# One VectorE product for the scaled messages of both lanes in the first hyperbolic sweep

### What is the reference?

```python
def mobius_add(x, y):
    x2 = jnp.sum(x * x, axis=-1, keepdims=True)
    y2 = jnp.sum(y * y, axis=-1, keepdims=True)
    xy = jnp.sum(x * y, axis=-1, keepdims=True)
    num = (1.0 + 2.0 * xy + y2) * x + (1.0 - x2) * y
    den = 1.0 + 2.0 * xy + x2 * y2
    return num / jnp.maximum(den, EPS)
...
messages = mobius_add(x[src], -x[dst])

def body(out, em):
    m, idx = em
    return (out.at[idx].set(mobius_add(out[idx], m)), None)
total, _ = jax.lax.scan(body, jnp.zeros((n, d)), (messages, dst))
```

### What was edited?

In the first sweep alone, the loop over two lanes with one multiplication each is replaced by one multiplication of two tensors of 128 x 2 x 128 values. The first operand is the two messages, which lie 100 tiles apart in `edges`; the second is the scale of 128 x 2 values, each read 128 times. The second sweep, in a later stage, keeps `fold_scaled`.

```diff
+def every_column(x):
+    return x[:].rearrange("p (v o) -> p v o", o=1).broadcast_to([P, V, D])
+
 class Lanes:
...
+    def messages(self, t):
+        return self.edges[:, D:].rearrange("p (v t d) -> p v t d", v=V, d=D)[:, :, t, :]
...
-                    fch.link(fold_scaled(nc, b, lanes.message(t)))
+                    fch.link(nc.vector.tensor_tensor(b.scaled[:], lanes.messages(t), every_column(b.be2), ALU.mult))
                     fold_out(nc, b, before(t), lanes.swept(t)).then_inc(state_done, 1)
```

### Where does the old version spend its time?

How to read it: one execution, slowest core, us unless ns; L and a number is a source line. 1 busy time by engine, 2 the same in 40 slices (tenths; PEclk the granted TensorE clock), 3 DMA queues, 4 the chain that set the end, 5 groups by cost and what they waited for, 6 DMA issues and landing times. The chain is left out here.

```text
span 6161.2 us, 95096 instructions
## 1 busy us (share of the span) xinstructions
PE 3823.8 (62%) x17445; PEld 2440.7 (40%) x17457; DVE 4077.8 (66%) x15964; ACT 3160.3 (51%) x9373; POOL 2923.6 (47%) x2841
## 2 busy tenths in 40 slices
PE   8888403999978856999943467766100043465664
PEld 5535203999964533444421245544100011133332
DVE  7699625999979953222267677778588878544463
ACT  7736302555534633555567555555466655555453
POOL 0026575666643621222200367757777744653257
PEclk9999756999999965999965699888555565677787
DMA  7700011110100037333368789876222233311022
GB/s 262 243 1 1 17 50 36 31 30 30 31 21 1 1 128 230 92 91 91 92 230 294 254 280 287 284 223 186 89 76 75 74 119 106 113 44 36 19 76 69
DMA packets 487168, 679.63 MB, mean 110 GB/s; under 512 B 126008, under 2 KB 260842, under 8 KB 486996
## 3 DMA queue, kind: packets, MB, share of 16 engines
q1 hardware_dynamic: 394452, 529.96, 26.4%
q0 software_dynamic: 92544, 147.98, 8.7%
HBM read 363.70 MB, written 329.33 MB: 112 GB/s over the span
## 5 line engine op out<-in xcount | busy, mean ns | idle before, releaser
L1305 POOL DMA_INDIRECT edge_from_rows<-normed_stream,edge_twice x200 | 213.3, 1067 | 489.1 <-DVE edge_twice L1576 383.5
L1274 ACT ACTIVATE mlp_g<-mlp_psG,mlp_b 128x512 f32<-128x512 f32 x392 | 269.3, 687 | 333.4 <-PE mlp_psG L1250 333.0
L1289 DVE SCALAR_TENSOR_TENSOR mlp_u<-mlp_psU,mlp_b,mlp_t 128x512 f32<-128x512 f32 x98 | 73.6, 751 | 532.5 <-PE mlp_psU L1256 532.5
L1305 POOL DMA_INDIRECT mlp_attr_rows<-in_edge_attr,dst_edge x200 | 199.1, 996 | 469.2 <-DMA attr_sorted<-mlp_attr_rows 429.5
L1084 PE MATMUL attend_psM<-ident,attend_prod 128*128 128x128 f32 x3200 | 390.1, 275 | 0.8 <-DVE attend_prod L1006 0.8
L936 POOL DMA_INDIRECT attend_hs<-normed,attend_gidx x200 | 282.4, 1412 | 221.3 <-ACT attend_gidx L1018 185.7
L1084 PEld LDWEIGHTS attend_psM<-ident,attend_prod 128*128 128x128 f32 x3200 | 382.8, 192 | 3.7 <-DVE attend_prod L1006 1.4
L1250 PE MATMUL mlp_psG<-mlp_t,mlp_w 128*128 128x512 f32 x784 | 355.5, 596 | 14.0 <-ACT mlp_t L1268 14.0
L2397 PE MATMUL fold_psF<-dst_through,ones 128*128 128x1 f32 x2 | 0.6, 348 | 584.2 <-PEq L141 584.2
L1256 PE MATMUL mlp_psU<-mlp_g,mlp_w 128*128 128x512 f32 x784 | 352.3, 592 | 0.0
L1305 POOL DMA_INDIRECT edge_rows<-out,dst_other x200 | 201.8, 1009 | 229.2 <-DVE edge_moved L2592 177.1
(11 more groups left out here) (575 smaller groups left out, 13525.8 us busy)
## 6 DMA issues: line engine op xcount, KB each, us to landing
normed_stream<-norm_xh SPq DMA_DIRECT2D x98, 512.0 KB, 2.9
edge_xh<-normed_stream SPq DMA_DIRECT2D x196, 256.0 KB, 5.8
norm_xin<-in_x SPq DMA_DIRECT2D x194, 256.0 KB, 3.2
own_rows<-edge_rows SPq DMA_DIRECT2D x50, 512.0 KB
update_xh<-own_rows SPq DMA_DIRECT2D x50, 512.0 KB, 3.9
normed<-norm_h SPq DMA_DIRECT2D x98, 256.0 KB, 2.7
attended<-norm_y SPq DMA_DIRECT2D x98, 256.0 KB, 2.7
moments_y<-attended SPq DMA_DIRECT2D x98, 256.0 KB, 4.2
```

Source lines behind the costliest of these rows:

```text
L1274: nc.scalar.activation(g[:, u % 2, m, :], psG[m][:], ACT.Gelu, bias=b1[:, m:m + 1]).then_inc(G_sb, 1)
L1305: pool.indirect_dma_start(out=dst, out_offset=None, in_=table, in_offset=bass.IndirectOffsetOnAxis(ap=idx, axis=0), bounds_check=bound, oo ...
```

### How long did it take before?

| | us |
|---|---|
| median of 3 runs | 6168.8 |
| lowest and highest | 6163.86, 6179.82 |
| the profiled execution's own time | 6162.93 |
| its span in the trace | 6161.2 |
| VectorE busy in the span | 4077.8 (66%) |
| GpSimd busy in the span | 2923.6 (47%) |
| ScalarE busy in the span | 3160.3 (51%) |

### What was expected?

GpSimd's gathers, one every 1.30 us, were taken to bound the stage; VectorE's 7 to 10 us saving becomes waiting, except 4 x 0.1 = 0.4 us in the tail. Forecast 6168 us, no measurable change, range 6160 to 6178 us.

### Did it help?

Change in run time: +0.15%.

| | before | after |
|---|---|---|
| median, 20 runs each | 6163.05 us | 6174.55 us |
| lowest and highest | 6149.87, 6179.82 | 6162.73, 6181.65 |
| ratio after to before | | 1.0015 (95%: 1.0008 to 1.0022) |
| span of the profiled execution | 6161.2 us | 6166.8 us |

The change makes the kernel slower, by 0.15%: some 9 us by the ratio, with 5 to 14 inside the interval (0.0008 and 0.0022 of 6163), and 11.5 us by the two medians. It is small and it is clear of the spread.

The account below looks back on a forecast made before the run.

Parts of the forecast that it names:

- The pace: In the first hyperbolic sweep, gathers not VectorE set the pace: one every 1.30 us, 520 of the stage's 535 us.
- The saving: VectorE saves 0.07 to 0.1 us a fold, 7 to 10 us over 100 folds, nearly all becoming longer wait for rows.
- this tail: After the stage's last gather four folds are left, 0.1 us saved in each: 0.4 us, all that counts.
- The gathers' own length: Each gather of the stage stays 1.00 us busy, untouched by the stage's many two-input operations.
- the way to slower: The longer product keeps GpSimd from writing descriptors; attention-stage gathers take 1412 ns, these 1000; slower by over 0.3%: chance 0.04.
- The culprit: The new 128x256 product of each fold holds GpSimd back 0.41 us, 100 times: 6210 us; slower by over 0.3%: 0.04.
- The size: Whole kernel: 6168 us, range 6160 to 6178 us, no measurable change; chance within 0.3%: 0.93.

### Why was the prediction wrong?

**The pace (right).** The prediction said that the gathers set the pace of the stage, one every 1.30 us, and that VectorE waits for them. So it is in both kernels: GpSimd's idle time in the sweep is issue alone, before and after, but for 11.0 us at the stage's start.

**The saving (right for the scaling, half of it for the engine).** It gave VectorE 7 to 10 us less to do and said that nearly all would become a longer wait for the same rows. The scaling's own busy time fell by 9.1 us (51.6 to 42.5). But other operations of the fold became longer: a small `tensor_scalar` of 128x2 was held in 30 of 100 folds (up to 403 ns instead of 169), where it had been in 13, and its group took 23.5 us instead of 19.8. VectorE's whole busy time in the sweep fell by 4.7 us, from 436.2 to 431.6. Its wait for the squares grew by 9.9, from 55.3 to 65.2 us, which looks like the saving but isn't: 5.6 us of it are the longer sweep. From the last gather's start to the start of the fold's last operation it is 19.6 us where it was 19.8; the prediction gave this tail 0.4 us.

**The gathers' own length (wrong).** The main cause of the outcome is that the 400 gathers of the sweep became longer, 405.6 us of GpSimd's time instead of 400.1, at unchanged gaps, which is the 5.6 us between the two profiled spans. The prediction named a longer gather as the way to slower and set it aside with the words that "the many two-input operations in this stage leave the 1.00 us untouched". That step failed. Before, the mean gather was indeed 1000 ns, but the shortest and longest were 992 and 1117, and this spread, which was not looked at, came from those operations and from the old scalings. A VectorE operation with two tensors of 128x128 in SBUF stretches a gather only if it is under way at one moment, about 127 ns after the gather's start, and began some 80 ns or more ahead of the gather; then by up to 140 ns in these two traces. Before and after, one was under way there in half of the 400 gathers. But before, it had begun early enough in 31, and after, with the last two operations of each fold 59 ns earlier and its scaling no longer held at times, in 131. Gathers of over 1.33 us from start to start went from 19 to 71 in 400.

**The culprit (wrong).** The way to slower was put down to the new product, at 0.41 us for each of 100. The product stood over that moment in none of the 400 gathers. Those that stretch them are old and unchanged operations: the two that end a fold (old state times a number, plus the scaled message), the four that write a chunk's messages, and the dot products. With the sweep run four times over, the changed code took 7828.5 us and the old 7807.1; with the second input of the fold's end and of the messages moved to PSUM, and the product as it was, the changed code took 7809.1, and no gather was stretched by over 10 ns under the operations with the moved input. With the old two scalings kept and one small product of 128x2 left out of each fold instead, four passes took 7833.6. So less work on an engine with time to spare was enough for the loss.

**The size.** The predicted 6168 us and its range to 6178 were built on three runs of before with a median of 6168.8. Over 20 runs it is 6163.05, and 6174.55 after is 0.15% above. The time lay in the range, but the range was mostly the spread of those three runs, so that it lay there is luck and not merit; the forecast of no measurable change did not hold.

**What isn't settled.** Why the old order is so quiet: it has 1.5 us extra a pass, and 1.4 with its fold's end delayed by 3 ns, where the changed order, delayed by 4, 13 and 33 ns, never came below 5.8 with both tensors in SBUF. No run put the changed order back by the whole 59 ns. That the old scalings are held at a fixed time in the gather and so set the place of what follows agrees with the traces, but was only argued.

### What carries over to other kernels?

When GpSimd's gathers set the pace as here, a VectorE saving gains next to nothing, and it may cost: it moves every two-input operation behind it against the gathers, and gathers that wait for such an operation are on the critical path. Look at the shortest and longest of the pacing instruction, not at its mean, before calling its duration fixed; a few per cent of stretched ones (31 of 400 by over 10 ns here) show what a shift can multiply. And when a delay is put in as a test, read from the trace how long it came out: four memsets of 60 ns each delayed the fold's end by 33 ns. If such an operation has to run beside gathers, an input in PSUM takes it out of their way (no stretched gather was left under the operations changed so), but look at where the others stand then: the old code became 18 us slower by it over four passes.

### What did the runs show of the hardware?

- A gather by indirect DMA has a short sensitive moment about 127 ns after its start. A VectorE operation of 128x128 with two SBUF inputs that is under way there, and began 80 ns or more ahead of the gather, delays it by the time from that moment to the operation's end (80 to 100 ns ahead it doesn't always), by up to 153 ns over all runs; 128x256 delayed it by 157 and 159 ns. With one of the two inputs in PSUM, 298 operations placed so delayed none by more than 8 ns. If VectorE's operation comes later, it is mostly VectorE that is held, and its operation mostly ends 320 to 325 ns after the gather's start.
- A multiplication of 128x128 by a number per partition, from SBUF to SBUF, is held at another moment: 40 of the 200 before took over 311 ns instead of 286, and mostly ended 1018 to 1023 ns after the start of the gather. It also delays a gather at the first moment (72 of 1600 in the old code with four passes, by 29 ns in the mean). With its result in PSUM it took 350 ns (343 to 356 in 800) and was never held. A `tensor_scalar` of 128x2, from SBUF to SBUF, took 169 ns in the median before and up to 426 where it was held, ending about 966 ns after the gather's start. The product of two tensors of 128x256 was not held in any trace (424 to 427 ns in the 400 of the changed code with four passes).
- A memset of 128x2 takes 60 ns in the trace, but in front of a product of 128x256 it delayed what follows by 4 ns, two by 13 and four by 33. This idle work cost nothing that was measured: with four of them in every fold, four passes took 7818.3 us by the median, and 7828.5 without, with overlapping executions.
